# Lambda from 32 short rows and a product with ones, ahead of the scores; the stacks zeroed first

## The chip, the cores and the metric

One Trainium2 chip, its 8 cores in use. Every core runs the same program on one of the 8 sequences of the batch; the cores exchange nothing. The metric is the device time of the slowest core in microseconds, lower is better.

## What is computed

A transformer layer on x of shape (8, 512, 256) in float32: differential attention, layer norm, a soft mixture of 8 experts, layer norm. The change touches one small quantity of the attention, lambda, one number per head:

```python
Q1, Q2 = split(X @ Wq.T); K1, K2 = split(X @ Wk.T); V = X @ Wv.T      # 16 heads, 2 x 16 and 32 wide
lam = exp(sum(lq1 * lk1, -1)) - exp(sum(lq2 * lk2, -1)) + 0.8          # (16,) from four (16, 16) arrays
attn = softmax(causal(Q1 K1^T / 4)) - lam * softmax(causal(Q2 K2^T / 4))
O = rmsnorm(attn @ V) * rms_scale * 0.2
x = layernorm(x + concat(O) @ Wo.T)
# then: dispatch and combine softmaxes against 8 x 128 normed slot embeddings,
# a gelu expert of width 1024 for each 128 slots, residual, layernorm
```

## The kernel before

The kernel is written by hand for five engines with explicit semaphores. One list, `ORDER` (from `attention_order`), holds the steps of the attention part as (kind, a, b); each engine walks the list in that order and does its own share of each kind, so the place of a step in the list is its place in the queue of every engine that has a share in it.

**The head of the list.** For each head group hg (4 groups of 4 heads) and b (0 for Q, 1 for K) there are the steps Q0, Q1, Q2, QK (TensorE, L486: projection to a PSUM bank of 128x512), QH (ScalarE, L744: the high part, rounded, to `stage`) and QL (VectorE, L942 or L945: the rest, as low part). SyncE writes both parts of `stage` to a scratch array in device memory (`qk_scr`, L438) and, once a group's Q and K are written, loads them again, spread to the layout that the scores want, into `q_stack` and `k_stack` (L428, `load_stack`). The stacks hold zeros between the loaded rows, so each stack is zeroed once before its first load: `stacks_zero` counts that, one increment per stack. There are two stages and two pairs of stacks. Groups 0 and 1 are projected ahead of the scores, then come V (L494) with its copies VE (L750), and the slot embeddings: SS on VectorE (mask and identity to bf16, then the slots' sums of squares, L956), a power on GpSimd (L855), NS on VectorE (the normed slots, L966), SN on TensorE (16 transposes, L502) with their copies SE.

**The scores.** For each of 16 heads five units S (TensorE, L513, and the mask added by L523) go to 4 PSUM banks. E of a unit is VectorE's maxima (`neg_max`, L982 and L986), then ScalarE's exponentials with their sums (L761). After a head's five units come CR (L996), CW (L1001: the weight of the second softmax, with `neg_lam`, which holds -lambda), CD (L1007 on VectorE, L864 on GpSimd), the transposes T (L538) and their copies TE. S runs 3 units ahead of E. Other steps are put between the units by due times, in units of E: `HEAD_STEPS`, `GROUP_STEPS`, `OTHER_STEPS`. `MISC` lists the steps whose result takes one of the PSUM banks 6, 7, 4, 5 in turn.

**Lambda before.** The four arrays, copied to all 128 partitions on the host ([128, 2, 2, 16, 16], 4 KB a partition), are loaded as `lam_in` by ScalarE's queue (L739), behind `staged` >= 2, which is the end of QL(0,1). LD (VectorE, L971 and L972: product of 128x512, sums to 128x32) stands behind the third unit of head 0, LA (ScalarE L753, the exponential; VectorE L975 and L976, difference and constant) behind the fifth. CW of head 0 is the first reader.

**Zeroing before.** GpSimd zeroes q_stack[0] (L849) first and q_stack[1], k_stack[1] (L856, L857) behind the power step of the slots; VectorE zeroes k_stack[0] (L935).

## Time and profile before

| | |
|---|---|
| median of 3 runs | 248.15 us (lowest 248.01) |
| profiled execution, its own time | 248.56 us |
| span of its slowest core, core 3 | 246.7 us |
| spans of the 8 cores | 243.9 to 246.7 us |
| VectorE busy | 194.4 us (79%) |
| ScalarE busy | 156.4 us (63%) |
| TensorE matmul busy | 216.1 us (88%) |

The span runs from the first to the last instruction of a core; the own time of the execution has some 1.9 us around it. A busy share is an average over stages with different limits. Engines in the rows: PE is TensorE's matmul, PEld its weight load, DVE VectorE, ACT ScalarE, POOL GpSimd, SP SyncE; a q behind a name is the engine's sequencer, which issues DMAs. Times are microseconds from the start of the span.

### The profile page before, as it was taken

Reading aid. Unit: us, or ns where it says so; the run is one execution under the profiler, and the core shown is the slowest. Engines: PE = TensorE matmul, PEld = TensorE weight load, DVE = VectorE, ACT = ScalarE, POOL = GpSimd, SP = SyncE. Lnnn points to the kernel's source line nnn. Section 1 sums busy time; section 2 is a strip of 40 time slices with the busy share of each in tenths; the row PEclk is TensorE's granted clock in tenths of the full one; section 3 lists DMA queues with packets and bytes.
Section 4 is the critical chain, followed back from the end, with each engine's and each line's share of the span. In section 5 each row is a group of like instructions: output and inputs, shape, how many; then the busy total and the mean of one; then the engine's idle time right before and its main releaser. Section 6 shows DMA issues by size and latency. Waiting matters only on the chain.

```text
span 246.7 us, 4424 instructions; the slowest of 8 cores (243.9 to 246.7 us)
## 1 busy us (share of the span) xinstructions
PE 216.1 (88%) x1576; PEld 180.9 (73%) x1576; DVE 194.4 (79%) x410; ACT 156.4 (63%) x446; POOL 74.6 (30%) x97
## 2 busy tenths in 40 slices
PE   0499297899999999999899899998997999999990
PEld 0383165588777877777787677778896999899990
DVE  2044347999999999998844778847999999999955
ACT  2010347999999999898853149839463798876000
POOL 6006400122212629326643280000000076392004
PEclk9999769999999999999999999999999999999996
DMA  6958868947825997000199900000088485000002
GB/s 85 363 175 201 177 160 189 159 175 142 184 102 95 180 380 294 1 3 0 23 335 309 343 20 0 0 3 0 12 337 333 159 323 205 0 0 3 0 1 85
DMA packets 10966, 34.27 MB, mean 139 GB/s; under 512 B 1600, under 2 KB 2624, under 8 KB 8640
## 3 DMA queue, kind: packets, MB, share of 16 engines
q1 hardware_dynamic: 10080, 31.17, 44.1%
q10 hardware_dynamic: 864, 2.82, 3.5%
q8 instruction: 12, 0.20, 0.4%
q14 instruction: 10, 0.08, 0.1%
HBM read 29.26 MB, written 4.72 MB: 138 GB/s over the span
## 4 chain that ended last, share of the span: by engine, by line
DVE 41%; PE 30%; ACT 12%; DMA 8%; issue 6%; POOL 2%; POOLq 0%; DVEq 0%
DVE neg_max L986 9%; ACT prob L761 8%; DVE w_lo L1114 5%; DMA qk_scr<-stage 4%; DMA w_qk<-in_w_qk 4%; PE psum L538 3%; DVE h_hi L1106 3%; DVE max_run L1118 3%; DVE h_lo L1107 3%; PE psum L595 2%; PE psum L486 2%; DVE prob L1007 2%; DVE logits L1137 2%; DVE neg_max L982 2%; DVE attn_t L992 1%
## 5 line engine op out<-in xcount | busy, mean ns | idle before, releaser
L761 ACT ACTIVATE prob<-psum,neg_max 128x512 f32<-128x512 f32 (+3 forms) x128 | 66.7, 561 | 2.7 <-DVE neg_max L986 2.5
L986 DVE TENSOR_REDUCE neg_max<-psum 128x1 f32<-128x384 f32 (+1 forms) x96 | 44.2, 502 | 3.9 <-PE psum L523 3.2
L538 PE MATMUL psum<-ident,prob 128*128 128x128 f32 x320 | 42.7, 274 | 1.4 <-POOL prob L864 1.4
L513 PE MATMUL psum<-k_stack,q_stack 128*128 128x512 f32 (+3 forms) x128 | 37.0, 367 | 2.5 <-ACT prob L761 2.4
L538 PEld LDWEIGHTS psum<-ident,prob 128*128 128x128 f32 x320 | 35.9, 142 | 3.5 <-issue 3.0
L864 POOL TENSOR_TENSOR prob<-prob,weight 128x128 f32<-128x128 f32 (+1 forms) x32 | 15.9, 519 | 55.1 <-DVE weight L1001 54.9
L677 PE MATMUL psum<-slots_t,w 128*128 128x128 f32 x256 | 30.0, 275 | 0.9 <-ACT slots_t L808 0.9
L761 ACT ACTIVATION_READ_ACCUMULATOR prob<-psum,neg_max 128x1 f32 x128 | 30.7, 240 | 0.0
L677 PEld LDWEIGHTS psum<-slots_t,w 128*128 128x128 f32 x256 | 29.3, 192 | 1.2 <-issue 1.2
L513 PEld LDWEIGHTS psum<-k_stack,q_stack 128*128 128x128 f32 x128 | 20.7, 191 | 9.3 <-ACT prob L761 5.9
L486 PE MATMUL psum<-x_t,w_qk 128*128 128x256 f32 x64 | 18.3, 425 | 9.7 <-DMA w_qk<-in_w_qk 9.7
L836 ACT ACTIVATE w_hi<-w 128x1024 fp32r<-128x1024 f32 x16 | 16.1, 1057 | 9.6 <-PE psum L690 7.4
L1114 DVE TENSOR_TENSOR w_lo<-w,w_hi 128x1024 fp32r<-128x1024 f32 x16 | 21.5, 1385 | 0.3 <-ACT w_hi L836 0.3
L818 ACT ACTIVATE h_sb<-psum,b_sb 128x128 f32<-128x128 f32 x64 | 17.9, 373 | 5.5 <-PE psum L677 5.5
L486 PEld LDWEIGHTS psum<-x_t,w_qk 128*128 128x128 f32 x64 | 12.9, 217 | 11.4 <-DMA w_qk<-in_w_qk 9.7
L769 ACT ACTIVATE attn_t<-psum 128x512 f32<-128x512 f32 (+1 forms) x33 | 17.0, 519 | 6.4 <-PE psum L538 6.3
L523 PE MATMUL psum<-mask_b,ident_b 128*128 128x256 bf16 (+1 forms) x80 | 20.9, 262 | 0.0
L688 PE MATMUL psum<-w_hi,h_hi 128*128 128x256 f32 x64 | 18.7, 293 | 0.7 <-DVE h_lo L1107 0.6
L689 PE MATMUL psum<-w_lo,h_hi 128*128 128x256 f32 x64 | 18.1, 282 | 0.0
L690 PE MATMUL psum<-w_hi,h_lo 128*128 128x256 f32 x64 | 18.1, 282 | 0.0
L744 ACT ACTIVATE stage<-psum 128x512 fp32r<-128x512 f32 x8 | 4.8, 598 | 20.1 <-DMA qk_scr<-stage 11.0
L916 POOL CAST comb_hi<-logits 128x512 fp32r<-128x512 f32 x8 | 6.0, 746 | 28.4 <-ACT logits L824 28.4
(142 smaller groups left out, 466.0 us busy)
## 6 DMA issues: line engine op xcount, KB each, us to landing
w<-in_w SPq DMA_DIRECT2D x16, 1024.0 KB, 9.3
qk_scr<-stage SPq DMA_DIRECT2D x16, 256.0 KB
q_stack<-qk_scr SPq DMA_DIRECT2D x8, 256.0 KB, 5.6
k_stack<-qk_scr SPq DMA_DIRECT2D x8, 256.0 KB, 6.6
slot_raw<-in_slot ACTq DMA_DIRECT2D x1, 1024.0 KB, 12.3
q_stack<-qk_scr SPq DMA_DIRECT2D x8, 128.0 KB, 5.1
k_stack<-qk_scr SPq DMA_DIRECT2D x8, 128.0 KB, 7.2
b_sb<-in_b SPq DMA_DIRECT2D x1, 1024.0 KB, 10.9
```

The costliest lines, as they stand in the source:

```text
L486: last = mm(misc_bank(n)[:, cols], w_qk[:, a, b, c, :], x_t[:, c, cols], start=c == 0, stop=c == DC - 1)
L513: mm(s_bank(n)[:, col:col + KEYS[qt]], q_stack[hg % 2][:, branch, a % GH, P * qt:P * qt + P], k_stack[hg % 2][:, a % GH, 0:KEYS[qt]], star ...
L523: mm(out, ident_b[:], mask_b[:, 0:blocks, :], start=False, stop=True, skip_group_check=True)\
L538: last = mm(t_bank(n)[:, col + P * (qt - j):col + P * (qt - j) + P], prob[a % P_SLOTS][:, branch, P_COL[qt] + P * j:P_COL[qt] + P * j + P] ...
L677: last = mm(h_bank(n)[:, S * q:S * q + S], w1_sb[k][:, c, P * hc:P * hc + P], slots_t[:, c, S * e:S * e + S], start=c == 0, stop=c == DC - 1)
L688: mm(eo_bank(e), hi, w2_hi[e % 2][:, hc, :], start=hc == 0, stop=False)
L689: mm(eo_bank(e), hi, w2_lo[k][:, hc, :], start=False, stop=False)
L690: last = mm(eo_bank(e), lo, w2_hi[e % 2][:, hc, :], start=False, stop=hc == HC - 1)
L761: last = ac(prob[a % P_SLOTS][:, branch, P_COL[qt]:P_COL[qt] + KEYS[qt]], s_bank(n)[:, col:col + KEYS[qt]], ACT.Exp, scale=-1.0, bias=neg_ ...
L818: last = ac(h_sb[e % 2][:, hc, :], h_bank(n)[:, S * q:S * q + S], ACT.Gelu, bias=b1_sb[:, e, hc:hc + 1])
L986: last = v.tensor_reduce(neg_max[:, a, branch, qt:qt + 1], s_bank(n)[:, col:col + KEYS[qt]], AX.X, ALU.min)
L1114: v.tensor_tensor(w2_lo[e % W_SLOTS][:, 4 * k:4 * k + 4, :], w2, w2_hi[e % 2][:, 4 * k:4 * k + 4, :].bitcast(F32), ALU.subtract).then_inc( ...
```

## The change

The host no longer spreads the arrays over 128 partitions. `lam_in` is 32 rows, one for each head and branch, of 48 numbers: the 16 of lq, the 16 of lk, and a row of a 32x16 matrix that holds -1 or 1 at the row's head. SyncE loads it behind the mask. LD takes product and sum of each row, LA exponentiates the 32 sums (ScalarE) and multiplies the selection matrix with them (VectorE), LP is a matmul with a 32x128 tile of ones, which gives the difference of the two exponentials for each head on all 128 partitions, and LR adds the constant. The five steps LD, LA, LP, LR and SS stand behind the projections of group 0, and LP takes a bank in `MISC`. GpSimd zeroes q_stack[1] and k_stack[1] ahead of its power step, not behind it. The new tiles have places of their own rather than a place in the slots' region.

```diff
-OTHER_STEPS = (("LD", 0, 0, 2.5), ("LA", 0, 0, 4.5))
...
-    order = first + [("SS", 0, 0)] + second + [(kind, j, 0) for j in range(NT) for kind in ("V", "VE")]
+    order = first + [(kind, 0, 0) for kind in ("LD", "LA", "LP", "LR", "SS")] + second + [(kind, j, 0) for j in range(NT) for kind in ("V", "VE")]
...
-MISC = [x for x in ORDER if x[0] in ("QK", "V", "SN", "MS", "RT")]
+MISC = [x for x in ORDER if x[0] in ("QK", "LP", "V", "SN", "MS", "RT")]
...
+        lam_in = keep("lam_in", [2 * H, 2 * DH + H])
+        lam_dot = keep("lam_dot", [2 * H, DH + 1])
+        lam_sel = keep("lam_sel", [2 * H, H])
+        ones = keep("ones", [2 * H, P])
...
-        lam_in, a = place("lam_in", [P, 2, 2, H, DH], a)
-        lam_dot, a = place("lam_dot", [P, 2, H], a)
...
                 sp.dma_start(mask[:], t["mask"]).then_inc(mask_in, 16)
+                sp.dma_start(lam_in[:], t["lam_in"]).then_inc(lam_in_s, 16)
...
+                    elif kind == "LP":
+                        pe.wait_ge(lam_ones, 1)
+                        pe.wait_ge(lam_split, 1)
+                        mm(misc_bank(n)[:, 0:H], ones[:], lam_sel[:], start=True, stop=True).then_inc(misc_ready, 1)
...
-                        if n == 2:
-
-                            act.wait_ge(staged, 2)
-                            act.dma_start(lam_in[:], t["lam_in"]).then_inc(lam_in_s, 16)
...
                         act.wait_ge(lam_dots, 1)
-                        ac(lam_dot[:], lam_dot[:], ACT.Exp).then_inc(lam_exps, 1)
+                        ac(lam_dot[:, DH:DH + 1], lam_dot[:, DH:DH + 1], ACT.Exp).then_inc(lam_exps, 1)
...
                 g.memset(q_stack[0][:].bitcast(F32), 0.0).then_inc(stacks_zero[0], 1)
+                g.memset(ones[:], 1.0).then_inc(lam_ones, 1)
...
+                g.memset(q_stack[1][:].bitcast(F32), 0.0).then_inc(stacks_zero[0], 1)
+                g.memset(k_stack[1][:].bitcast(F32), 0.0).then_inc(stacks_zero[1], 1)
                 pool.wait_ge(slot_squares, 1)
                 g.tensor_tensor(slot_sq[:, 1], slot_sq[:, 0], half[:, 0:E], ALU.pow).then_inc(slot_norms, 1)
-                g.memset(q_stack[1][:].bitcast(F32), 0.0).then_inc(stacks_zero[0], 1)
-                g.memset(k_stack[1][:].bitcast(F32), 0.0).then_inc(stacks_zero[1], 1)
...
                         dve.wait_ge(lam_in_s, 16)
-                        chain(v.tensor_tensor(lam_in[:, 0], lam_in[:, 0], lam_in[:, 1], ALU.mult))
-                        v.reduce_sum(lam_dot[:], lam_in[:, 0], AX.X).then_inc(lam_dots, 1)
+                        chain(v.tensor_tensor(lam_dot[:, 0:DH], lam_in[:, 0:DH], lam_in[:, DH:2 * DH], ALU.mult))
+                        v.reduce_sum(lam_dot[:, DH:DH + 1], lam_dot[:, 0:DH], AX.X).then_inc(lam_dots, 1)
                     elif kind == "LA":
                         dve.wait_ge(lam_exps, 1)
-                        chain(v.tensor_tensor(neg_lam[:], lam_dot[:, 1], lam_dot[:, 0], ALU.subtract))
-                        v.tensor_scalar(neg_lam[:], neg_lam[:], -LAMBDA_INIT, None, ALU.add).then_inc(lam_ready, 1)
+                        v.tensor_scalar(lam_sel[:], lam_in[:, 2 * DH:], lam_dot[:, DH:DH + 1], None, ALU.mult)\
+                            .then_inc(lam_split, 1)
+                    elif kind == "LR":
+                        m = misc("LP", a, b)
+                        dve.wait_ge(misc_ready, m + 1)
+                        v.tensor_scalar(neg_lam[:], misc_bank(m)[:, 0:H], -LAMBDA_INIT, None, ALU.add)\
+                            .then_inc(misc_free[MISC_BANK[m]], 1)
+                        dve.wait_ge(*misc_read(m))
+                        dve.sem_inc(lam_ready, 1)
...
-        "lam_in": over_rows(np.stack([np.stack([lq1, lq2]), np.stack([lk1, lk2])])),
+        "lam_in": np.concatenate([np.concatenate([lq1, lq2]), np.concatenate([lk1, lk2]),
+                                  np.concatenate([-np.eye(H), np.eye(H)])], axis=1).astype(np.float32),
```

## Rows read from the trace of the kernel before

**Rows 1.** All cores: span and mean granted clock; the slowest.

```profile
core 3: 246.7 us, clock 0.979
```

**Rows 2.** Chain that ended last, core 3, from 0 us: start, length, what.

```profile
9.70 5.97 PE psum L486 x16
...
17.09 10.74 DMA qk_scr<-stage
...
33.18 2.69 PE psum L502 x16
...
38.16 0.61 DVE lam_in L971
...
42.26 0.19 DVE neg_lam L975
```

**Rows 3.** Chain on core 0, around the first score matmul: start, length, what.

```profile
28.24 6.44 DMA k_stack<-qk_scr
...
34.72 0.50 PE psum L513
```

**Rows 4.** Timeline, 0 to 36 us: start, length, engine, line, tiles, count.

```profile
1.65 0.42 SPq L412 DMA_DIRECT2D mask<-in_mask  x1
...
9.70 9.41 PE L486 MATMUL psum<-x_t,w_qk 128*128 128x256 f32 x32 [9.70 <-DMA w_qk<-in_w_qk]
...
16.31 0.69 DVE L945 TENSOR_TENSOR stage<-psum,stage 128x512 fp32r<-128x512 f32 x1 [1.48 <-ACT stage L744]
17.09 0.34 ACTq L739 DMA_DIRECT2D lam_in<-in_lam_in  x1
17.23 0.23 DVE L952 CAST ident_b<-ident 128x128 bf16<-128x128 f32 x1 [0.22 <-DVE stage L945]
...
18.94 5.31 PE L494 MATMUL psum<-w_v,x_t 128*128 128x512 f32 x12
...
20.57 1.65 POOL L855 TENSOR_TENSOR slot_sq<-slot_sq,powers 128x8 f32<-128x8 f32 x1 [16.20 <-DVE slot_sq L956]
20.59 2.13 SPq L428 DMA_DIRECT2D q_stack<-qk_scr  x4
...
25.61 1.80 POOL L857 MEMSET k_stack<- 128x2048 f32 x1
27.85 1.71 SPq L428 DMA_DIRECT2D k_stack<-qk_scr  x4
...
29.23 3.78 PE L494 MATMUL psum<-w_v,x_t 128*128 128x512 f32 x4 [4.98 <-DVE stage L945]
```

**Rows 5.** DMA issues over the whole span: KB each, us to landing.

```profile
lam_in<-in_lam_in ACTq DMA_DIRECT2D x1, 512.0 KB, 9.6
...
mask<-in_mask SPq DMA_DIRECT2D x1, 64.0 KB, 13.5
```

**Rows 6.** Windows: busy time of engines (count), clock, DMA share, GB/s.

```profile
10.00:12.00 2.00, 2.00 (x6) 1.55 (x6) 0.00 (x0) 0.00 (x0) 0.00 (x0) 1.00 1.07 439
...
16.00:18.00 2.00, 2.00 (x11) 1.77 (x10) 1.47 (x6) 0.28 (x1) 0.00 (x0) 1.00 0.45 138
...
22.00:24.00 2.00, 2.00 (x6) 0.72 (x4) 0.00 (x0) 0.00 (x0) 2.00 (x2) 1.00 1.01 184
...
30.00:32.00 2.00, 2.00 (x4) 0.67 (x2) 2.00 (x6) 0.00 (x0) 0.00 (x0) 0.50 1.05 145
...
45.00:50.00 5.00, 4.66 (x30) 3.52 (x30) 4.85 (x13) 4.79 (x19) 1.09 (x3) 1.00 1.04 135
```

**Rows 7.** Timeline of ScalarE around the old LA step.

```profile
36.94 0.69 ACT L761 ACTIVATE prob<-psum,neg_max 128x512 f32<-128x512 f32 x1 [0.33 <-DVE neg_max L986]
...
40.18 0.58 ACT L761 ACTIVATE prob<-psum,neg_max 128x384 f32<-128x384 f32 x1 [0.88 <-DVE neg_max L986]
...
41.99 0.24 ACT L753 ACTIVATE lam_dot<-lam_dot 128x32 f32<-128x32 f32 x1
43.27 0.69 ACT L761 ACTIVATE prob<-psum,neg_max 128x512 f32<-128x512 f32 x1 [1.04 <-DVE neg_max L986]
```

More of the change, by code:

```diff
@@ L97, in attention_order @@
     first, second = ([(kind, hg, b) for b in range(2) for kind in ("Q0", "Q1", "Q2", "QK", "QH", "QL")] for hg in range(2))
-    order = first + [("SS", 0, 0)] + second + [(kind, j, 0) for j in range(NT) for kind in ("V", "VE")]
+    order = first + [(kind, 0, 0) for kind in ("LD", "LA", "LP", "LR", "SS")] + second + [(kind, j, 0) for j in range(NT) for kind in ("V", "VE")]
     order += [("NS", 0, 0)] + [(kind, n // 2, n % 2) for n in range(SN_PIECES) for kind in ("SN", "SE")]
-    steps = [(at, (kind, a, b)) for kind, a, b, at in OTHER_STEPS]
-    steps += [(NU * (H // 2 + 2 * n + k) + 3.4, (kind, n, 0)) for n in range(SN_PIECES) for k, kind in enumerate(("NH", "NL"))]
+    steps = [(NU * (H // 2 + 2 * n + k) + 3.4, (kind, n, 0)) for n in range(SN_PIECES) for k, kind in enumerate(("NH", "NL"))]
     steps += [(NU * h + at, (kind, h, b)) for h in range(H) for kind, b, at in HEAD_STEPS]
@@ L323, in layer @@
          o_squared, ms_ready, inv_ready, wide_ready, dve_chain, pool_chain, slot_squares, slot_norms,
-         slots_normed, inverted, weighed, scaled, scaled_p, mask_ready, lam_dots, lam_exps, lam_ready, wo_scaled, consts_ready, eps_ready) = (sem(x) for x in (
+         slots_normed, inverted, weighed, scaled, scaled_p, mask_ready, lam_dots, lam_exps, lam_split, lam_ones, lam_ready, wo_scaled, consts_ready, eps_ready) = (sem(x) for x in (
              "misc_ready qk_hi staged scores_ready masked exp_done trans_ready o_ready o_copied "
              "o_squared ms_ready inv_ready wide_ready dve_chain pool_chain slot_squares slot_norms "
-             "slots_normed inverted weighed scaled scaled_p mask_ready lam_dots lam_exps lam_ready wo_scaled consts_ready eps_ready").split())
+             "slots_normed inverted weighed scaled scaled_p mask_ready lam_dots lam_exps lam_split lam_ones lam_ready wo_scaled consts_ready eps_ready").split())
         misc_free = {k: sem(f"misc_free{k}") for k in BANKS}
```

## The prediction, made before the change was run

> **What bounds the kernel now.** I read the cores first, to fix whose time counts: core 3 is the slowest at 246.7 us [rows 1]. Then the chain that ended last, as it says which wait of each stage ends latest; then the timeline and the windows of the first 50 us, the only stretch that the change touches. The reader is to see two stretches.
>
> First, the head, up to the first score matmul (L513). The projections of head group 0 end on TensorE at 15.67, the low part of the second one (K) is handed to the scratch write at 17.09, and then the chain is one DMA, qk_scr<-stage, for 10.74 us [rows 2]. Everything behind it starts at its landing, 27.85: SyncE's k_stack loads [rows 4], and by way of ScalarE and VectorE the slot norm and, from 33.18, 16 slot transposes of 2.69 us [rows 2]. On core 0 the scores are released by the k_stack load instead, 6.44 us long [rows 3]. So two chains of nearly the same length hang on one landing. Beside that DMA the old lam_in load of 512 KB leaves ScalarE's queue at 17.09 [rows 4] and takes 9.6 us to land [rows 5]: it is in flight for nearly the whole of the critical write.
>
> Second, head 0 of the scores. VectorE does LD among the first maxima (from 38.16) and LA at 42.26 [rows 2]; ScalarE, which does the softmax exponentials, stands idle for 0.88 us and again for 1.04 us waiting for VectorE's neg_max [rows 7]. From 45 to 50 us VectorE is busy 4.85 of 5 us and ScalarE 4.79 [rows 6]: neither has slack, so time saved ahead of that is not made up elsewhere, and a shift of the start runs through to the end.
>
> **The change part by part.** The sum is made against the profiled execution (248.56 us, span 246.7), which stands 0.41 above the median 248.15.
>
> (a) 512 KB less in the critical write's window. The trace shows no run without it, so bounds: at the fastest rate near it, 439 GB/s, 524,288 bytes are 1.2 us of transfer; at the rate of 22 to 24 us, 184 GB/s with the DMA engines' share at 1.01, they are 2.85 us [rows 6]. The critical write's rows of 2 KB make slower traffic than lam_in's rows of 4 KB, so the truth lies inside. I take 2.0, the middle. All of it shows at the landing of 27.85, as both k_stack and the slot chain start there.
>
> (b) The new lam_in is 32 rows of 192 bytes, issued on SyncE behind the mask at about 2.1 us. That costs SyncE some 0.4 us [the mask's issue, rows 4] while it waits for the first stage, 14.1. The mask lands 13.5 us after its issue [rows 5], at 15.2; I take about 15.6 for lam_in, before 17.0, when VectorE is through with the second QL (L945) [rows 4]. Bounds: nothing, or the rival D below.
>
> (c) The lambda steps, now between QL(0,1) and SS. VectorE: product, row sum and selection, each at the size of the old 128x16 operations, 0.19 us [rows 2] (the old product over 512 columns took 0.61); ScalarE's exponential 0.24 [rows 7]; the matmul of 32 rows and 16 columns is not in the trace, at most one 256-column pass of L486, 0.38, twice; I take 0.4; LR 0.2. From 17.04 the sum gives LP done at 18.3 and LR at 18.5. Three queues are held:
> - TensorE: LP stands ahead of QK(1,0). Its start slips from 15.67 to 18.3. QK(1,0) and QK(1,1) take 3.43 together (9.70 + 9.41 less 15.67), V0 to V2 5.31 [rows 4], so TensorE is through at 27.1 rather than 24.25. V3 waits for QL(1,1), which with (a) comes at 27.2 rather than 29.2. So the cover is just enough: 2.6 us of slip, no cost. Without that cover V3 (3.78 us, from 29.23 [rows 4]) would still have until the slot transposes can begin, 33.18 less (a) [rows 2].
> - VectorE: LR before SS moves SS from 17.23 to 18.5 [rows 4]; its squares were through ahead of GpSimd's power step at 20.57 [rows 4], 3.3 us at most, so QL(1,0) starts at about 21.9. Nobody needs that: SyncE issues its scratch writes only after the k_stack loads (29.56, then 27.6), V2 waits for its bank until 22.6 but is reached at about 25.
> - ScalarE waits for lam_dots between QH(0,1) and QH(1,0), idle time in which it waited for stage_out anyway until 20.59. Cost zero.
>
> (d) The memsets. q_stack[1] and k_stack[1] were done at 27.41 by GpSimd and took 5.2 us behind the power step (22.22) [rows 4]; put behind the first memset they are through before 10, an estimate. Their readers, the group 1 loads, come after the k_stack loads of group 0 and four scratch writes, past 33 us. Gain zero. GpSimd's power step, 1.65 us behind the squares, goes from 20.57 to about 21.9, ending at 23.6 [rows 4]; NS needs it at 27.3. Cost zero.
>
> (e) TensorE's clock. It is 0.50 from 30 to 32 us [rows 6], behind an idle stretch of 5 us (24.25 to 29.23) [rows 4]. With (c) that idle stretch almost vanishes. Where the slot transposes are last (core 3), they get cheaper than 2.69, but then k_stack is next, landing 0.2 to 0.3 us earlier than the transposes end. Bounds 0 and 0.25; I take 0.1, as most cores are of core 0's kind.
>
> (f) Old LD and LA out of head 0. ScalarE's gaps of 0.88 and 1.04 sum to 1.92, and its exponential of 0.24 lies between, part of it on the path: about 2.0 [rows 7]. What is late next is ScalarE itself: from its first exponential, 36.94, to head 1's, 43.27, are 6.3 us [rows 7], of which 4.3 are its work on head 0, so head 1 can begin at 41.2 instead of 43.27. VectorE follows, as the reciprocal of head 0 waits for that work too. Lower bound: VectorE's wide work alone, the product at 0.61 [rows 2] and the row sum over the same columns at as much, 1.2. Upper: from LD's start, 38.16, to LA's end, 42.26 + 0.38, are 4.5 us [rows 2]; less two units of maxima at some 0.65 each, 3.2 us, if VectorE alone set the pace; the 45 to 50 window says both do. I take 2.0, by ScalarE's rows.
>
> (g) One more entry in the bank list moves every later bank by one. The banks' previous readers stay the same kind of step; zero.
>
> Sum: 2.0 + 0.1 + 2.0 = 4.1 us. Bounds 1.2 + 0 + 1.2 = 2.4 and 2.85 + 0.25 + 3.2 = 6.3. The profiled execution would become 244.5 and the median 244.1, 1.6% faster. A measurement of this kernel can tell about 2%, 5 us, from no change.
>
> **The rivals.**
>
> A. Only the start moves: the 2 us of head 0 come back as other waits on VectorE, because it is as full as ScalarE from 43 us on. For it: 4.85 of 5 us busy. Against: VectorE's work also shrinks there, by 1.2 + 0.4. Gain 2.1, time 246.0.
>
> B. The DMA relief is not there: the write's time is that of its own packets. For it: from 16 to 18 us the DMA share is only 0.45 at 138 GB/s [rows 6], yet the first scratch writes need from 14.13 until 20.59 to land. Against: from 22 to 24 it is 1.01 [rows 6]. Gain of (a) 0.2, time 245.9. The Trainium skill ("DMA: Bandwidth & Descriptors", Anatomy of one DMA) speaks for B: it puts most of a DMA's fixed cost into the write receipt of the target, heaviest for HBM. By that rule alone the bytes of another load would matter little and the sum would be 2.3; the 0.45 row agrees with it, the 1.01 row does not.
>
> C. Both parts at their upper side: (a) 2.8 and (f) 2.4 with the 0.2 of (e), as the next load (q_stack, 20.59) starts earlier too. Gain 5.4, time 242.7: faster by over 2%.
>
> D. TensorE becomes the bound, by LP. What stands behind it needs 0.4 for itself, 3.43 for the projections, 5.31 for V0 to V2, 1.8 for V3 (a third of that, at full clock) and 2.7 for the slots: 13.6 us to the first score. With its wait ended at 17.9 that is 31.5, while the DMA chain gives 35.9 - 2.1 = 33.8; it decides from 20.2 on. If the small load landed as late as the old one, 26.7 (17.09 + 9.6 [rows 4, 5]), LP could start at 27.8 and the scores at 41.4 instead of 35.9: 5.5 lost, 2.0 won in head 0, time 251.6, slower than before. Against: it is issued 15 us earlier, and the mask just ahead of it lands at 15.2.
>
> E. The change doesn't take the work off the window, as by an added table load (1.3 us) before the early exponential. One table load stands before the copies and none before the later exponentials in the timeline, so the loaded table already holds both. It would hit idle time anyway and give the forecast, so its chance is counted there.
>
> **How the numbers follow.** Forecast 0.54 (243.2 to 245.3 for it alone), A 0.13, B 0.14, C 0.15, D 0.04. The range reaches over A, B and C and leaves out D and the last part of the bounds: 242.4 to 246.7. Faster by over 2% (under 243.2) is C and a little of the forecast's edge: 0.20; within 2%: 0.77; slower: 0.03.
>
> **What would show it.** In the changed kernel: the chain's qk_scr<-stage piece at 8 to 9.5 us instead of 10.74; k_stack issued near 25.9 on core 3 and the first score matmul 2 us ahead of before; TensorE's idle time ahead of V3 under 1 us and its clock at full level through the slot transposes; no VectorE operation of 0.6 us other than maxima in head 0; ScalarE's first exponential of head 1 4.3 us behind its first of head 0 rather than 6.3. I would be wrong if the landing stays at 27.8 (B), if QK(1,0) starts after 21 us (D), or if the time from the first score matmul to the end does not fall by 2 us (A).

## The result, and the profile after

The changed kernel takes 244.6 to 245.2 us, where the kernel before takes 248.0 to 249.9: the ratio is 0.986 (95% interval 0.982 to 0.990), so 1.4% or 3.5 us faster. Beside another reference (r1, below) the ratio is 0.989 (0.984 to 0.994), 2.7 us. Half of the executions of both kernels had a die at a lower clock and are left out of these figures, as in every ratio below; with them the medians are 252.25 after and 251.42 before. The profiled execution took 245.16 us, its slowest core 243.1.

```profile
core 0: 243.1 us, clock 0.986
...
core 4: 241.7 us, clock 0.979
...
die 0 (median of its cores): 242.8 us, clock 0.982
```

To compare two executions core by core I use four marks of each core's timeline and take the median over its 8 cores: the issue of the first k_stack load, the start of the first score matmul (called the first score), the distance between the first exponentials of heads 0 and 1, and the time from the first score to the end.

| us, medians over 8 cores | k_stack issue | first score | head 0 to head 1 | first score to end | ratio to before (95%) |
|---|---|---|---|---|---|
| before | 25.99 | 34.01 | 6.33 | 211.16 | |
| changed | 22.10 | 32.61 | 4.04 | 209.48 | 0.986 (0.982 to 0.990) |
| changed again (r1) | 22.48 | 33.14 | 4.04 | 209.08 | 0.989 (0.984 to 0.994) |

The head, up to the first score, gave 1.4 and 0.9 us, the rest 1.7 and 2.1. Now the slowest core, core 0, in the chain that ended last (start, length, what), to be read against [rows 2, 3]:

```profile
9.92 5.94 PE psum L487 x16
...
17.28 6.04 DMA qk_scr<-stage
...
24.63 9.42 DMA k_stack<-qk_scr
...
34.09 0.49 PE psum L518
```

The critical write took 10.74 us on core 3 and 9.40 on core 0 before, and takes 6.04 on core 0 now. But the last k_stack load, 6.44 on core 0 before [rows 3], now takes 9.42, and the first score stands at 34.09 after 34.72. All four k_stack loads of that core (KB each, us from issue to landing):

```profile
k_stack<-qk_scr SPq DMA_DIRECT2D x2, 256.0 KB, 7.8
k_stack<-qk_scr SPq DMA_DIRECT2D x2, 128.0 KB, 8.4
```

The small load took 13.8 us to land from its issue at 2.1, so at 15.9, as forecast:

```profile
lam_in<-in_lam_in SPq DMA_DIRECT2D x1, 6.0 KB, 13.8
```

The timeline of core 0 (start, length, engine, line), which answers to [rows 4]:

```profile
17.34 0.16 DVE L973 TENSOR_TENSOR lam_dot<-lam_in 32x16 f32<-32x16 f32 x1
...
17.97 0.22 DVE L977 TENSOR_SCALAR lam_sel<-lam_in,lam_dot 32x16 f32<-32x16 f32 x1 [0.27 <-ACT lam_dot L754]
...
18.34 0.36 PE L501 MATMUL psum<-lam_sel,ones 32*128 32x16 f32 x2 [2.50 <-DVE lam_sel L977]
...
18.63 3.72 PE L487 MATMUL psum<-x_t,w_qk 128*128 128x256 f32 x16
18.73 0.17 DVE L982 TENSOR_SCALAR neg_lam<-psum 128x16 f32<-128x16 f32 x1 [0.55 <-PE psum L501]
...
22.18 7.03 PE L495 MATMUL psum<-w_v,x_t 128*128 128x512 f32 x16
...
23.34 1.72 SPq L429 DMA_DIRECT2D k_stack<-qk_scr  x4
...
25.10 2.44 SPq L439 DMA_DIRECT2D qk_scr<-stage  x4
...
29.05 1.91 PE L507 MATMUL psum<-ident,slot_n 128*128 128x128 f32 x16
```

The lambda steps run from 17.34 to 18.90, within 0.4 us of the working. TensorE starts the group 1 projections at 18.63 and takes 3.72 for the 16. Its slot transposes end at 30.96 and it idles until 34.09. On core 4 the same work looks different:

```profile
17.16 6.67 PE L487 MATMUL psum<-x_t,w_qk 128*128 128x256 f32 x16
23.66 7.03 PE L495 MATMUL psum<-w_v,x_t 128*128 128x512 f32 x16
30.52 1.91 PE L507 MATMUL psum<-ident,slot_n 128*128 128x128 f32 x16
```

and its windows (columns as in [rows 6]):

```profile
17.00:20.00 3.00, 3.00 (x9) 2.42 (x9) 2.52 (x14) 0.00 (x0) 0.00 (x0) 0.50 0.62 195
```

The 16 projections take 6.67 us, with the granted clock at 0.50 (1.2 GHz, the lower of its two levels; the upper is 2.4), after TensorE had stood from 14.15 to 16.65 ahead of LP. Over the two executions of the changed kernel that was so, fully, on 9 of 16 cores, in part on 2 more. On core 4 the slot transposes, ending at 32.4, release the scores: TensorE is the bound there, and so on 4 of the 8 cores here and 5 of 8 in r1. On core 0, and on one more core of each execution, the idle stretch ahead of the first score has the same effect later:

```profile
32.00:34.00 2.00, 0.00 (x0) 0.00 (x0) 0.00 (x0) 0.00 (x0) 0.00 (x0) 1.00 0.49 128
...
36.00:38.00 2.00, 2.00 (x9) 1.55 (x7) 1.98 (x5) 2.00 (x9) 0.00 (x0) 0.50 0.66 235
```

The granted clock is full from 32 to 34, while TensorE idles, and half when it works from 36 to 38. Next, ScalarE's first exponentials of heads 0 and 1 (core 0), against [rows 7]:

```profile
35.42 0.69 ACT L762 ACTIVATE prob<-psum,neg_max 128x512 f32<-128x512 f32 x1 [3.61 <-DVE neg_max L995]
...
39.45 0.73 ACT L762 ACTIVATE prob<-psum,neg_max 128x512 f32<-128x512 f32 x1
```

The gap of 1.04 us is gone, and the distance is 4.03.

One wait is new. From head 3 to head 4 the first exponentials stand 5.5 us apart on every core before, and 5.9 to 7.3 us on 6 of the 16 cores of the two executions after. On those cores ScalarE waits for the scratch writes of a stage that it is to fill again, 0.3 to 1.7 us; here on core 7 (start, length):

```profile
50.86 0.60 ACT L745 ACTIVATE stage<-psum 128x512 fp32r<-128x512 f32 x1 [0.91 <-DMA qk_scr<-stage]
```

### The profile page after: what moved, and what is told of

Same layout as the page of the kernel before. It is cut to its first block, busy times and chain, and to the rows that moved or that the text cites. A ratio compares the mean times of both kernels' runs of the same rounds, so it can differ in the third digit from the quotient of the medians.

```text
span 243.1 us, 4430 instructions; the slowest of 8 cores (240.0 to 243.1 us)
## 1 busy us (share of the span) xinstructions
PE 213.8 (88%) x1578; PEld 181.1 (74%) x1578; DVE 193.6 (80%) x410; ACT 156.4 (64%) x446; POOL 74.8 (31%) x98
## 4 chain that ended last, share of the span: by engine, by line
DVE 37%; PE 36%; DMA 10%; ACT 6%; issue 6%; POOL 2%; SPq 0%; POOLq 0%; DVEq 0%
DVE neg_max L995 7%; PE psum L543 5%; DVE w_lo L1123 5%; DMA k_stack<-qk_scr 4%; DMA x_t<-in_x_t 4%; PE psum L518 3%; PE psum L487 3%; ACT prob L762 3%; DVE h_hi L1115 3%; DVE max_run L1127 3%; DVE h_lo L1116 3%; PE psum L600 2%; DMA qk_scr<-stage 2%; DVE prob L1016 2%; DVE logits L1146 2%
## 5 line engine op out<-in xcount | busy, mean ns | idle before, releaser
L518 PE MATMUL psum<-k_stack,q_stack 128*128 128x512 f32 (+3 forms) x128 | 38.0, 380 | 3.7 <-DMA k_stack<-qk_scr 3.1
L866 POOL TENSOR_TENSOR prob<-prob,weight 128x128 f32<-128x128 f32 (+1 forms) x32 | 15.9, 518 | 54.9 <-DVE weight L1010 54.7
L682 PEld LDWEIGHTS psum<-slots_t,w 128*128 128x128 f32 x256 | 29.3, 192 | 1.2 <-issue 1.2
L518 PEld LDWEIGHTS psum<-k_stack,q_stack 128*128 128x128 f32 x128 | 21.7, 198 | 9.1 <-DMA k_stack<-qk_scr 3.4
L487 PE MATMUL psum<-x_t,w_qk 128*128 128x256 f32 x64 | 19.0, 434 | 9.9 <-DMA x_t<-in_x_t 9.9
L528 PE MATMUL psum<-mask_b,ident_b 128*128 128x256 bf16 (+1 forms) x80 | 21.4, 267 | 0.0
L693 PE MATMUL psum<-w_hi,h_hi 128*128 128x256 f32 x64 | 18.7, 293 | 0.7 <-DVE h_lo L1116 0.6
L918 POOL CAST comb_hi<-logits 128x512 fp32r<-128x512 f32 x8 | 6.0, 745 | 28.4 <-ACT logits L825 28.4
L1016 DVE TENSOR_SCALAR prob<-prob,weight 128x512 f32<-128x512 f32 (+1 forms) x32 | 13.8, 471 | 0.0
```

The source lines that it names most:

```text
L487: last = mm(misc_bank(n)[:, cols], w_qk[:, a, b, c, :], x_t[:, c, cols], start=c == 0, stop=c == DC - 1)
L518: mm(s_bank(n)[:, col:col + KEYS[qt]], q_stack[hg % 2][:, branch, a % GH, P * qt:P * qt + P], k_stack[hg % 2][:, a % GH, 0:KEYS[qt]], star ...
L528: mm(out, ident_b[:], mask_b[:, 0:blocks, :], start=False, stop=True, skip_group_check=True)\
L682: last = mm(h_bank(n)[:, S * q:S * q + S], w1_sb[k][:, c, P * hc:P * hc + P], slots_t[:, c, S * e:S * e + S], start=c == 0, stop=c == DC - 1)
L693: mm(eo_bank(e), hi, w2_hi[e % 2][:, hc, :], start=hc == 0, stop=False)
L1016: last = v.tensor_scalar(p2, p2, weight2[:, a, qt:qt + 1], None, ALU.mult)
```

## The experiments

The same marks for every kernel below, each from one profiled execution; "none" where too few executions were left for an interval.

| us | k_stack issue | first score | head 0 to 1 | first score to end | ratio to before |
|---|---|---|---|---|---|
| e1 old load back | 25.16 | 34.80 | 4.04 | 209.77 | 0.996 (0.994 to 0.999) |
| e2 steps late | 22.45 | 32.81 | 6.72 | 211.58 | 0.996 (0.994 to 0.998) |
| e3 writes held | 22.18 | 32.36 | 4.05 | 214.55 | 1.008 (1.004 to 1.011) |
| e4 28 fillers | 22.43 | 36.89 | 4.04 | 208.81 | 1.006 (1.004 to 1.008) |
| e5 10 fillers | 22.16 | 34.81 | 4.04 | 208.85 | none |
| e6 no q loads | 21.70 | 31.84 | 4.04 | 208.89 | one run |
| e7 wide writes | 19.99 | 31.65 | 4.04 | 208.82 | 0.979 (0.974 to 0.985) |
| e8 LP behind | 22.36 | 32.23 | 4.05 | 209.46 | none |
| e9, r2 both | 20.16, 20.20 | 28.38, 28.34 | 4.04 | 208.85, 209.04 | 0.970 (0.963 to 0.976) |
| e10 zero late | 22.41 | 34.91 | 4.04 | 209.00 | none |
| e11 before, wide | 21.94 | 33.78 | 6.33 | 211.53 | none |
| e12 before, zero early | 26.13 | 34.56 | 6.34 | 211.25 | 1.006 (1.001 to 1.011) |
| e13 load alone | 22.31 | 33.51 | 6.07 | 211.12 | 0.994 (0.991 to 0.996) |
| e14 zero late, other form | 22.62 | 33.23 | 4.05 | 209.63 | 0.990 (0.985 to 0.994) |

**What the old load cost.** e1 puts it back.

```diff
                     if kind == "QH":
+                        if n == 2:
+                            act.wait_ge(staged, 2)
+                            act.dma_start(old_in[:], t["old_in"]).then_inc(old_in_s, 16)
...
```

> The changed kernel with the old 512 KB load put back in its old place on ScalarE's queue, behind QL(0,1), into a tile that nobody reads: the head pays for the old traffic, all else is as changed. Stage medians over the 8 cores so far: k_stack loads issued at 26.0 before and 22.1 changed, first score matmul at 34.0 and 32.6, first exponential of head 1 less that of head 0 6.33 and 4.03. Theory 1 (the head is bound by the total of the DMA engines' work up to the k_stack landing, so only the load's own share of it counts): k_stack issued again at about 26, the first score at about 34.0, the spacing stays at 4.0, and the time is 1.2 to 1.5 us above the changed kernel. Theory 2 (the landing of the critical write decides alone, as the prediction had it): first score 3.5 to 4 us later than changed, above 36. Theory 3 (the load does not matter, the write's own packets do): k_stack issue stays near 22, and the time is that of the changed kernel.

The k_stack issue went to 25.2, 2.7 to 3.1 us behind the changed kernel's two executions, and the first score to 34.8, 1.7 to 2.2 us behind them. The time is 0.7 to 1.0% over theirs by the ratios, 1.8 to 2.6 us. (The profiled execution took 250.1 us, where the eight behind the ratio took 246.2 to 249.1, so its marks may stand a little high.) Theory 3 falls, and theory 2's 36 was not reached. Theory 1 had the kind right and its 1.2 to 1.5 too small; part of the excess is TensorE's clock, as on 5 of these cores it was at 0.50 behind the idle stretch ahead of the first score and head 1 to head 2 took 5.7 to 7.2 us instead of 4.9.

**What head 0 was worth.** e2 puts the four lambda steps back to their old due times.

```diff
-    order = first + [(kind, 0, 0) for kind in ("LD", "LA", "LP", "LR", "SS")] + second + ...
+    order = first + [("SS", 0, 0)] + second + ...
+    steps = [(at, (kind, 0, 0)) for kind, at in (("LD", 2.5), ("LA", 4.5), ("LP", 4.55), ("LR", 4.6))]
```

> The changed kernel with its small load, but LD, LA, LP and LR at the due times 2.5, 4.5, 4.55 and 4.6 of the scores, where LD and LA stood before. Theory 1 (what head 0 lost was the work and the wait of LD and LA in the middle of VectorE's maxima): LD is short now, so the 0.88 gap of ScalarE goes, but the wait for the exponential stays and VectorE now waits for a matmul too, so the spacing between the first exponentials of head 0 and head 1 is 5.2 to 6.0 us rather than 4.0, and the time is 1 to 2 us above the changed kernel. First score within 0.3 us of the changed kernel's 32.6. Theory 2 (VectorE and ScalarE are both full after head 0, and the time of head 0 is not worth anything at the end): time equal to the changed kernel within 0.5 us in spite of the wider spacing. Theory 3 (LP ahead of the second group's projections costs the head something): first score earlier than 32.6 by over 0.5 us.

The distance is 6.7 us, wider than expected, and 2.1 us of it arrive at the end (211.58 after 209.48). VectorE's rows on core 0 show two waits in a row in place of the one before:

```profile
37.59 0.22 DVE L978 TENSOR_SCALAR lam_sel<-lam_in,lam_dot 32x16 f32<-32x16 f32 x1 [1.51 <-ACT lam_dot L755]
38.35 0.17 DVE L983 TENSOR_SCALAR neg_lam<-psum 128x16 f32<-128x16 f32 x1 [0.55 <-PE psum L502]
```

Theory 1 holds, theory 2 falls: the time of head 0 is worth something at the end. On core 0 the distance is 6.07 us, as on every core of e13 below; in both the clock was full for nearly all of head 0. On the five cores with 6.7 to 6.85 it fell to 0.50 there, and on core 1 of these VectorE waited 1.12 us for LP instead of 0.55. So some 0.7 us of the 2.7 look like the clock's.

**Why the k_stack loads got longer.** e3 holds back the writes behind them, e6 leaves out the loads ahead of them.

```diff
+                    if n == 2:
+                        sp.wait_ge(stack_in[0], 16 * N_LOADS)
```

> The changed kernel with SyncE's four scratch writes of group 1 held back until the stack loads of group 0 have landed. In the changed kernel the last k_stack load takes 9.4 us on core 0 instead of 6.4 before. Theory 1 (the k_stack loads share the DMA engines with the group 1 writes issued right behind them, 1 MB): the last k_stack load takes 5 to 6.5 us, the first score moves from 32.6 to 29.5 to 31, where TensorE's slot transposes end, and the time falls by 1.5 to 3 us unless the later group 1 loads hold up head 4. Theory 2 (they wait for the q_stack loads issued just ahead, 768 KB, and the group 1 writes do not matter): last k_stack load still near 9 us, first score within 0.5 us of 32.6, time the same.

```profile
k_stack<-qk_scr SPq DMA_DIRECT2D x2, 256.0 KB, 7.7
...
k_stack<-qk_scr SPq DMA_DIRECT2D x2, 128.0 KB, 8.3
```

As long as in the changed kernel (7.8 and 8.4 above). Theory 2 holds. The hold itself cost 5 us further on: the group 1 writes went out at 32.8 on core 3 instead of 24.0, and everything queued on SyncE behind them slipped; there ScalarE waited 3.3 us for the stage to be free (L747).

```diff
-                    for m in range(2):
+                    for m in range(2) if (hg, b) != (0, 0) else ():
...
```

> The changed kernel without the four q_stack loads of group 0, 768 KB (the scores of heads 0 to 3 are then those of zero queries). Holding back the group 1 writes left the last k_stack load at 9.3 us. Theory 1 (the k_stack loads share the engines with the q_stack loads issued 3 to 4 us ahead): k_stack issued 1 to 2 us earlier as well, last k_stack load 4 to 6 us, first score bound by the slot transposes at 29 to 31. Theory 2 (a load of rows just written to device memory takes 9 us whatever is beside it): last k_stack load still 8 us or more, first score within 1 us of 32.6.

```profile
k_stack<-qk_scr SPq DMA_DIRECT2D x2, 256.0 KB, 4.2
k_stack<-qk_scr SPq DMA_DIRECT2D x2, 128.0 KB, 4.7
```

Half. So the k_stack loads share the DMA engines with the q_stack loads. Before, these were issued 6.4 us ahead (20.58 and 26.95 on core 0) and mostly through; now 3.6 us ahead. The earlier landing of the write was paid back by a longer load. The first score moved only to 31.8 because TensorE, released by nothing but its own slot transposes on all 8 cores, was next.

**TensorE's clock.** e4 and e5 put unread matmuls ahead of the wait for the first score.

```diff
+                        if n == 0:
+                            for _ in range(28):          # e5: 10
+                                mm(psum[:, 3, 0:P], ident[:], ident[:], start=True, stop=True)
```

> The changed kernel with 28 matmuls of identity by identity, unread, ahead of TensorE's wait for the first score. In the changed kernel TensorE idles from 31.0 to 34.1 on core 0 and its granted clock is 0.50 from 36 to 38 us. Theory 1 (that idle stretch costs the scores of heads 0 and 1 their clock and about 0.3 us at the end, since the part from head 1's first exponential to the end grew from 204.0 to 204.3): clock 1.00 from 34 to 40, time 0.2 to 0.6 us lower. Theory 2 (TensorE has slack in head 0): clock restored and the time the same within 0.2 us; if the fillers outlast the k_stack landing on a core, its first score slips by that.

> As the run with 28 fillers, but 10 of them, which at the 0.223 us each that those took are 2.2 us: they end before the k_stack landing, and TensorE's idle stretch ahead of the first score shrinks from 3 to about 1 us. With 28 the first score slipped to 36.9, but from it to the end took 208.8 us, against 209.5 in the changed kernel and 211.2 before. Theory 1 (the idle stretch of 3 us costs the first scores their clock, and the change opened it, since the slot transposes now end 3 us ahead of the k_stack landing): granted clock 1.00 through heads 0 and 1, first score at 32.6, from there to the end 208.8, time 0.5 to 0.8 us below the changed kernel. Theory 2 (the 208.8 came from transfers that had more time during the fillers, not from the clock): 209.5 and the time of the changed kernel.

On core 3 of e4:

```profile
32.54 6.42 PE L514 MATMUL psum<-ident 128*128 128x128 f32 x56
38.71 0.47 PE L521 MATMUL psum<-k_stack,q_stack 128*128 128x512 f32 x1
```

The fillers took 6.2 us and held up the scores, so both lost in the head (the ten as well: where the projections had run slow, nothing was left to fill). From first score to end both take 208.8 against 209.5 and 209.1, but so does e7, without fillers. The clock was full at the first scores on all cores with fillers, as e4 was to bring about. Still it can't be the cause of the medians' difference, as in the changed kernel it was low there on only 2 of 8 cores in each execution, and cost those 0.2 to 0.5 us. The other part is the wait at head 4 shown above, 0.4 to 1.8 us on 6 of 16 cores: with the scores later by the fillers, or the writes quicker (e7), it is gone on all cores but one of e5. (The rest of the first execution's 209.5 lies behind the last head, 0.4 to 0.7 us on four cores, as on some cores of before and e4.) So theory 2 of e5, that the transfers had more time, has the larger share. As a cure the fillers fail.

**LP's place.** e8 moves LP and LR behind the group 1 projections.

```diff
-    order = first + [(kind, 0, 0) for kind in ("LD", "LA", "LP", "LR", "SS")] + second + ...
+    order = first + [(kind, 0, 0) for kind in ("LD", "LA", "SS")] + second + [("LP", 0, 0), ("LR", 0, 0)] + ...
```

> The changed kernel with LP and LR behind the projections of group 1 instead of ahead of them. In two executions of the changed kernel TensorE stands still for 2.8 us ahead of LP on every core, and on 9 of 16 cores the 16 matmuls behind it then take 6.4 to 6.8 us instead of 3.7, as at half clock, and on 2 more 5.2 to 5.3; there the scores are mostly released by the slot transposes at 31.6 to 34.3. Theory 1 (LP's pause costs the head a slow clock on those cores, and TensorE ends the head there): the 16 matmuls take 3.5 us on all cores, the slot transposes end near 29, the scores are released by the k_stack load on all cores, first score median 32 to 32.6 instead of 32.9, worst core no later, time 0 to 1 us below the changed kernel. Theory 2 (the k_stack load binds nearly the same everywhere, so the pause is covered, as the prediction had it): first score median within 0.3 us, same time; TensorE idles longer ahead of the first score.

TensorE on core 4:

```profile
7.35 9.30 PE L487 MATMUL psum<-x_t,w_qk 128*128 128x256 f32 x32 [7.35 <-DMA w_qk<-in_w_qk]
...
26.64 1.94 PE L507 MATMUL psum<-ident,slot_n 128*128 128x128 f32 x16 [0.57 <-DVE slot_n L968]
30.74 0.50 PE L518 MATMUL psum<-k_stack,q_stack 128*128 128x512 f32 x1 [2.17 <-DMA k_stack<-qk_scr]
```

All 32 projections now run in one stretch on every core, and the k_stack load releases the scores on all 8. The first score gained 0.4 to 0.9 us. But the transposes end 1.6 to 3.6 us ahead of it, and the next windows of core 4 show what that costs:

```profile
33.00:36.00 3.00, 3.00 (x10) 1.99 (x11) 2.26 (x6) 3.00 (x13) 0.00 (x0) 0.50 0.89 229
```

The clock was at 0.50 in the first scores of 7 cores, and on 6 of them head 1 to head 2 took 5.3 to 7.1 us instead of 4.9. By the median span of the cores, 242.3 us as in the changed kernel, nothing was won: the slow clock was moved from the projections to the scores.

**The writes.** Each write to the scratch array was of 8 groups of 16 rows. e7 lays the scratch array out by part, so that a write is 128 rows in one run, with 6 loads of 128 KB for each stack; e11 is the same edit in the kernel before.

```diff
-        qk_scr = nc.dram_tensor("qk_scr", [HG, 2, GH, 2, 2 * DH, N], F32).ap()
+        qk_scr = nc.dram_tensor("qk_scr", [HG, 2, 2, P, N], F32).ap()
...
-                        sp.dma_start(qk_scr[a, b].rearrange("h m (l r) n -> l (h m) r n", l=2)[part],
+                        sp.dma_start(qk_scr[a, b, part],
```

> The changed kernel with the scratch array laid out by part, so that each write of a stage part is 128 rows in one run rather than 8 groups of 16, and each stack is loaded by 6 transfers of 128 KB instead of 4 of 128 and 256. In the trace the completions of the stage writes count 9 for each write where all other transfers count 16, and from 14 to 18 us the DMA share is 0.36 and 0.45 with only these writes in flight: they run on half of the engines. Theory 1 (half the engines sit idle while the writes of group 0 go out, and the head is bound by them): share near 0.9 from 14 to 18 us, q_stack issue at 16.5 to 17.5 instead of 18.4, k_stack issue at 20 instead of 22.1, first score at 30 to 31.5, time 1 to 2.5 us lower. Theory 2 (device memory takes the writes no faster, or the four more issues of 0.43 us eat it): first score within 0.5 us of 32.6, time the same.

The DMA share from 14 to 16 us, on core 3:

```profile
14.00:16.00 2.00, 0.11 (x1) 0.00 (x0) 1.01 (x3) 0.60 (x1) 0.00 (x0) 1.00 1.01 375
```

That is 1.01 instead of 0.43 on core 3 of the changed kernel; on core 0 it is 0.85 instead of 0.36. The k_stack issue came at 20.0, 2.1 to 2.5 us earlier, and the time fell by another 1%. The issue stands ahead of the k_stack loads, so their new shape has no part in it; at the later marks the two aren't told apart. The Trainium skill ("DMA: Bandwidth & Descriptors", Why a DMA increments its semaphore by 16 and not by 1) has the engines of a transfer as the largest number up to 16 that divides both sides' slowest dimension, here 8 before and 16 after; the shares agree, under 0.5 before and well over it after. Then TensorE is the bound, on all 8 cores; core 0's chain:

```profile
17.79 6.70 PE psum L486 x16
24.49 6.87 PE psum L494 x16
31.35 1.75 PE psum L506 x16
```

Here the projections took 6.70 us; where they took 3.65 (3 cores) the first score came at 29.0 to 29.9, elsewhere at 31.3 to 33.3. That is the prediction's rival D, by another road: not a late load, but a pause and the clock behind it.

> The run before this and the wide scratch writes together. With the wide writes alone the k_stack loads went out at 20.0 and landed before TensorE was ready on every core: the scores were released by the slot transposes on all 8, at 29.0 to 29.9 where the 16 matmuls behind LP ran at full clock and at 31.3 to 33.3 where they did not. Theory 1 (TensorE with its pause and its clock is the bound there): first score at 27.5 to 29.5 on all cores, time 2.5 to 4 us below the wide writes alone, 7 to 9 us (3 to 3.5%) below the kernel before. Theory 2 (the loads' landing is next right behind, at about 30): first score 29.5 to 30.5 on all cores, released by k_stack, 1 to 2 us below the wide writes alone.

> LP behind the projections of group 1 together with the wide scratch writes, once more for its time: in the first execution the first score was at 28.4, the undisturbed cores spanned 236.7 to 237.9. Expected a ratio of 0.965 to 0.972 to the kernel before, 7 to 8.5 us, against 0.989 of the changed kernel beside its own reference. If a cost outside the head had been hidden by the disturbed cores: 0.975 or more.

Both edits together: first score 28.4 in both executions, ratio 0.970 (0.963 to 0.976), 7.6 us below the kernel before, so more than either edit alone. The chain of r2's core 3 has no slow piece left (12 V matmuls and 16 transposes):

```profile
20.81 5.42 PE psum L494 x12
26.22 1.75 PE psum L506 x16
```

**The zeroing.** e10 puts it back behind GpSimd's power step.

```diff
-                g.memset(q_stack[1][:].bitcast(F32), 0.0).then_inc(stacks_zero[0], 1)
-                g.memset(k_stack[1][:].bitcast(F32), 0.0).then_inc(stacks_zero[1], 1)
                 pool.wait_ge(slot_squares, 1)
                 g.tensor_tensor(slot_sq[:, 1], ...).then_inc(slot_norms, 1)
+                g.memset(q_stack[1][:].bitcast(F32), 0.0).then_inc(stacks_zero[0], 1)
+                g.memset(k_stack[1][:].bitcast(F32), 0.0).then_inc(stacks_zero[1], 1)
```

> The changed kernel with q_stack[1] and k_stack[1] zeroed behind GpSimd's power step, as before. Theory 1 (nobody waits for them: the loads of group 1 are issued past 33 us and the memsets would end at 29.3): time and all stage medians those of the changed kernel within the scatter of two executions, 0.3 us. Theory 2 (the loads of group 1 start later, or GpSimd's memsets slow VectorE's slot norm, 3.26 us, which they now lie beside): slot norm over 3.6 us, time 0.3 us or more above.

Neither: the first score fell back to 34.9, by 1.8 to 2.3 us, and the slot norm kept its 3.26. What stood was the small operation ahead of it. VectorE and then GpSimd, core 3:

```profile
22.72 0.69 DVE L947 TENSOR_TENSOR stage<-psum,stage 128x512 fp32r<-128x512 f32 x1 [1.17 <-ACT stage L745]
23.56 4.42 DVE L964 TENSOR_SCALAR slot_sq<-slot_sq 128x8 f32<-128x8 f32 x1
28.02 0.20 DVE L966 RECIPROCAL slot_sq<-slot_sq 128x8 f32<-128x8 f32 x1
```

```profile
22.70 3.52 POOL L858 MEMSET q_stack<- 128x4096 f32 x1
26.15 1.81 POOL L859 MEMSET k_stack<- 128x2048 f32 x1
```

The 128x8 tensor_scalar (L964) needs 0.17 us in the changed kernel and takes 4.42 here; the reciprocal behind it starts at once. It ends at 27.98, the second memset at 27.96: it was not let in between the two memsets either. The larger operation at 22.72, from PSUM, ran beside the same memset in 0.69. e14 keeps the late memsets and writes the blocked operation in another form.

```diff
+                chain(v.memset(norm_scale[:], float(D) ** -0.5))
...
-                        chain(v.tensor_scalar(slot_sq[:, 1], slot_sq[:, 1], 1e-12, float(D) ** -0.5, ALU.max, ALU.mult))
+                        chain(v.scalar_tensor_tensor(slot_sq[:, 1], slot_sq[:, 1], 1e-12, norm_scale[:], ALU.max, ALU.mult))
```

> The changed kernel with the zeroing late, where VectorE's first NS operation, a tensor_scalar of 128x8, stood 4.42 us until GpSimd's memset had ended; here that operation is a scalar_tensor_tensor with a tile of constants as second input, same values. The larger stage operations of VectorE that lay beside the same memsets, from PSUM and with two inputs, took their usual 0.69. Theory 1 (only the form of tensor_scalar with one input from SBUF is shut out by a running memset): the operation takes 0.2 us, slot transposes and first score as in the changed kernel, 32.6 to 33.1, though the memsets run beside NS. Theory 2 (any operation on SBUF waits for the memset, or the power step's result comes late): it stands as long as before, first score at 34.9.

```profile
23.20 0.69 DVE L949 TENSOR_TENSOR stage<-psum,stage 128x512 fp32r<-128x512 f32 x1 [2.01 <-ACT stage L746]
24.04 0.17 DVE L966 SCALAR_TENSOR_TENSOR slot_sq<-slot_sq,norm_scale 128x8 f32<-128x8 f32 x1
24.24 0.20 DVE L967 RECIPROCAL slot_sq<-slot_sq 128x8 f32<-128x8 f32 x1
```

```profile
22.34 3.52 POOL L859 MEMSET q_stack<- 128x4096 f32 x1
```

The operation takes 0.17 us beside the running memset, the reciprocal behind it 0.20, and the first score is the changed kernel's again, ratio 0.990. Theory 1 holds. The Trainium skill ("SBUF — State Buffer", Who interferes with whom) has GpSimd and VectorE share one pair of ports, as a lock that the loser waits for over the whole instruction; tensor_scalar can take it, while two inputs from SBUF meet only a GpSimd instruction that reads. Both rows agree.

> The kernel before with only the zeroing of q_stack[1] and k_stack[1] moved ahead of GpSimd's power step. In the kernel before the memsets end at 27.4 and VectorE's slot steps (NS) begin at 29.3, so nothing meets. Theory 1 (the late zeroing costs only where NS comes while it runs): first score at 34.0, time that of the kernel before within 0.3 us. Theory 2 (the late zeroing costs by itself, through the transfers or GpSimd's power step): first score earlier by over 0.5 us.

In the kernel before, moving the zeroing gains nothing: ratio 1.006, first score 34.6. That theory 1 expects, but not the half per cent and the half microsecond above. One of the four times behind the ratio, 252.57 us, stands well apart from the other three, which average 0.3% above before. In the profile TensorE's clock was low in the slot transposes on 4 cores (2.9 to 3.7 us instead of 1.9), as before on 4. Whether the zeroing has a part in the rest stays open.

> The changed kernel's small load alone: the lambda steps at their old due times and the second zeroing at its old place. The same with the zeroing early gave a first score at 32.8 and a ratio of 0.996 to before. With the load small, NS becomes ready at about 23.7, while the late memsets run until 28. Theory 1 (VectorE's first NS operation, 128x8, stands until GpSimd's memset has ended): that operation takes 3 to 4.5 us instead of 0.17, slot transposes not before 31, first score at 34 to 35, time that of the kernel before or up to 1.5 us above, so the whole relief of the load is lost. Theory 2 (what the late zeroing costs needs the early lambda steps): first score at 32.8, ratio 0.996.

The operation took 3.1 us on core 0 and 3.5 on core 3, the transposes began at 30.2 or later, first score 33.5: most, not all, of the head's gain is lost, less than I expected. The ratio, 0.994, is not worse than e2's 0.996. Between these two the distance from head 0 to head 1 differed too (6.07 and 6.72): e13 has no idle stretch ahead of the first score, and the clock was full for nearly all of head 0. So the pair doesn't isolate the zeroing.

> The kernel before with the wide scratch writes alone, no part of the change. If the head before was bound by the DMA engines' work up to the k_stack landing, and half of them idled during the writes: k_stack issue at 23 to 24.5 instead of 26.0, first score at 31.5 to 33 instead of 34.0, time 1 to 2.5 us below the kernel before, about as much as the same edit gave the changed kernel (2.3 us by the ratios 0.979 and 0.989). If the old 512 KB load takes the place that this frees: first score within 0.7 us of 34.0, time within 0.7 us.

First score 33.8 only, though the k_stack loads went out at 21.9: the blocked operation took 3.4 us here as well (core 3), and the transposes released the scores on all cores. The four executions left for the comparison took 247.4 to 249.2 us, the two of the kernel before 248.2 and 249.7, so no gain can be told.

> The changed kernel itself once more, so that it has many runs beside the kernel before on the chip of the next three. The first comparison gave a ratio of 0.986 (0.982 to 0.990). Expected 0.984 to 0.989, which is 2.7 to 4 us, and stage medians over the cores as then: k_stack loads issued at 22.1, first score matmul at 32.6, spacing of the first exponentials of heads 0 and 1 4.0 us, first score to the end 209.5.

The ratio as expected, the first score 0.5 us later.

## Why the prediction was right or wrong

The direction and the place of the gains held. The size, 4.1 us forecast, came out at 2.7 to 3.5, and four of the steps behind it failed in whole or in part: the reach of (a), the cover in (c), the zero of (d) and the clock of (e).

- **(a) mis-sized, and its reach wrong.** At the write's landing the medians moved by 3.5 to 3.9 us for the 2.0 of the sum; e1 puts 2.7 to 3.1 of that down to the load, so the truth lay about at the upper bound of 2.85 and not in the middle. "All of it shows at the landing", and from there at the first score, failed: there the gain was 0.9 to 1.4 instead of 2.1. One reason is that the k_stack loads now lie beside the q_stack loads and take longer (e6). The other is (c): on 9 of 16 cores it was no longer these loads that released the scores. What the load is worth at the first score depends on its surroundings: 1.2 us with the lambda steps late (e2 against before, the zeroing moved as well), 1.7 to 2.2 with them early (the changed kernel against e1). That a stretch bound by the DMA engines' work is shortened only by the work removed fits these numbers, but no run shows it by itself. Rival B is refuted by e1, and e3 refutes the writes of group 1 as the cause of the longer loads. (The section of the Trainium skill that the prediction names for B, "DMA: Bandwidth & Descriptors", Anatomy of one DMA, describes DMAs issued by GpSimd; these were issued by SyncE and ScalarE.)
- **(b) held:** landed at 15.9 on core 0.
- **(c) The durations held, the conclusion failed.** LP at 18.3 to 18.7, LR at 18.9 on core 0. But "2.6 us of slip, no cost" counted TensorE's work at full clock. After the pause it ran at half clock on 9 of 16 cores, 3 us more, and on 8 of these it ended the head. e8 and e9 show it: without the pause none is slow, and removing it is worth 0.4 to 0.9 us of first score in the changed kernel and, with the DMA chain shortened, 3.3 (31.65 to 28.38).
- **(d) failed.** "Gain zero" looked only for readers of the stacks. The gain is 1.8 to 2.3 us of first score (e10), because (a) brings NS forward from 29.3 into the time of the late memsets, which shut out one VectorE operation (e14). In the kernel before it gains nothing (e12): the step is the cover of (a), not a gain of its own.
- **(e) held for the slot transposes, failed for the rest.** They took 1.9 us on every core, where before they took 2.7 to 3.0 on four. But the low clock moved to the group 1 projections, and on 2 of 8 cores to the first scores, so a gain of 0.1 became a part of the loss in (c).
- **(f) held:** 2.3 us in head 0 for 2.0. By the medians 1.7 to 2.1 of it arrive at the end, and e2 takes it away and loses 2.1 to 2.5 there. The prediction's own sign for rival A was a fall of less than 2 us from the first score to the end, and the first execution has 1.7. Yet A had the time come back as waits on VectorE; what takes it, as far as the traces show, is the wait of ScalarE for the stage at head 4 and, on 4 of 16 cores, the clock. So A's mechanism is refuted, though a small part of its effect is there.
- **D, the slower rival,** had the right engine and the wrong trigger, and was given 0.04 as a whole.

The metric is the slowest core, and the clock and the wait at head 4 strike some cores and not others. In the executions of r1 the median core gained 3.3 us (245.9 to 242.6) and the slowest 2.7.

What stays open: the interaction of the parts. Load and zeroing together (e2) and early steps and zeroing together (e1) gave 0.4% each, the load alone (e13) 0.6%, the change 1.1 to 1.4%; no run has the early steps alone, and the intervals do not tell whether the parts add up. Why the same pause drops the clock on some cores and not on others is not known: in e1, with the same pause, none was slow in full and 2 of 8 in part.

## What to carry to other kernels

When a step is said to cost nothing because it is covered, look again after the other parts of the change have moved: here the zeroing was free only as long as the slot norm came late. When a transfer is removed so that later ones start earlier, ask what the earlier issue will run beside. And a wait put into the middle of a TensorE stretch costs more than its length if the clock falls behind it. Put the dependent matmul where other matmuls stand ahead of it, and look whether the pause only moves to the next wait, as in e8.

## What the runs showed of the hardware that was not expected

- GpSimd's memset of SBUF shut out VectorE's tensor_scalar of 128x8 on SBUF until two memsets in a row had ended (4.42 us instead of 0.17, e10), but neither scalar_tensor_tensor with two SBUF inputs (0.17, e14), nor reciprocal (0.20, e14), nor an operation with an input from PSUM (0.69).
- After a pause of 2.5 to 3.2 us TensorE's clock fell to 0.50 on 9 of 16 cores and in part on 2, the same program and nearly the same pause; the 16 projections then took 6.6 instead of 3.7 us. In e1, with the same pause, it fell on none of 8 in full and on 2 in part.
- Writes of 128 rows in 8 groups kept the DMA share at 0.36 and 0.43 from 14 to 16 us (cores 0 and 3), the same rows in one run took it to 0.85 and 1.01.
- Four k_stack loads, 768 KB, landed after 7.8 to 8.4 us with as many q_stack loads issued 3.6 us ahead, and after 4.2 to 4.7 us without them; 1 MB of writes behind them made no difference (e3, 7.7 to 8.3).
